# Three per-batch products of a fused attention and expert kernel, placed on GpSimd between the halves of a scatter

**Profiler page.** One profiled execution on the slowest core, in us unless ns is written; L12 is line 12 of the kernel. 1 busy time (PEld: TensorE's weight loads), 2 busy tenths in 40 slices (PEclk: granted clock), 3 DMA queues, 4 the chain that ended last, 5 costly groups with the idle time before them and its releaser, 6 DMA issues.

```text
span 357.1 us, 8118 instructions
## 1 busy us (share of the span) xinstructions
PE 313.1 (88%) x2239; PEld 270.8 (76%) x2239; DVE 250.8 (70%) x828; ACT 242.3 (68%) x552; POOL 163.7 (46%) x208
## 2 busy tenths in 40 slices
PE   7878999898998998979989898995899999999900
PEld 7347596694885957948759898985899999999900
DVE  2558989899899978797798755378633453433395
ACT  5796896987977879879577666773465565665500
POOL 5000000632704507237054058748888886576750
PEclk9889999999999999999999999999999999999965
DMA  6794000100100101001001322322533433231678
GB/s 170 187 414 177 0 2 1 32 31 3 53 7 19 47 0 37 25 7 54 2 24 37 91 65 82 84 49 66 148 107 84 105 85 82 70 82 36 233 235 271
DMA packets 26475, 29.49 MB, mean 83 GB/s; under 512 B 4101, under 2 KB 21040, under 8 KB 26176
## 3 DMA queue, kind: packets, MB, share of 16 engines
q1 hardware_dynamic: 22112, 20.51, 19.1%
q0 software_dynamic: 4320, 8.47, 7.3%
HBM read 17.20 MB, written 12.22 MB: 82 GB/s over the span
## 4 chain that ended last, share of the span: by engine, by line
PE 53%; DVE 26%; issue 8%; ACT 4%; DMA 2%; POOL 2%; DVEq 1%; POOLq 0%; ACTq 0%; SPq 0%
PE ps L1409 14%; PE ps L1265 6%; PE ps L1323 4%; PE ps L1395 3%; PE ps L1397 3%; PE ps L1396 3%; PE ps L1299 2%; PE ps L1238 2%; DVE O L914 2%; PE ps L1314 2%; DVE Ms L909 2%; PE ps L1381 2%; PE ps L1273 2%; DVE PT L879 2%; DVE Cum L812 2%
## 5 line engine op out<-in xcount | busy, mean ns | idle before, releaser
L465 POOL DMA_INDIRECT expert_rows<-HR,SlotI x64 | 69.9, 1092 | 21.6 <-issue 21.3
L453 POOL TENSOR_TENSOR PadP<-IdRw 128x1 f32<-128x1 f32 x48 | 13.7, 284 | 127.9 <-DVE HR L961 119.5
L1409 PE MATMUL ps<-W,G 128*128 x568 | 69.8, 275 | 0.0
L1409 PEld LDWEIGHTS ps<-W,G 128*128 128x128 f32 x568 | 66.8, 192 | 0.0
L476 POOL DMA_INDIRECT expert_out<-YS,Ids x55 | 57.9, 1052 | 17.1 <-issue 16.6
L1395 PE MATMUL ps<-XThi,W1b 128*128 128x256 f32 x124 | 37.6, 303 | 7.8 <-DVE XTlo L1122 5.5
L677 ACT ACTIVATE G<-ps 128x512 f32<-128x512 f32 x62 | 36.8, 599 | 10.8 <-PE ps L1397 6.9
L1299 PEld LDWEIGHTS ps<-VG,PT 128*128 128x128 f32 x256 | 32.1, 192 | 6.6 <-issue 3.3
L699 ACT ACTIVATE YS<-ps,Ids 128x128 f32<-128x128 f32 x55 | 17.7, 366 | 27.4 <-PE ps L1409 27.4
L1238 PE MATMUL ps<-Wvg,HT 128*128 128x512 f32 x64 | 34.6, 624 | 0.5 <-issue 0.5
L1397 PE MATMUL ps<-XThi,W1b 128*128 128x256 f32 x124 | 34.9, 282 | 0.0
(11 more groups left out here) (223 smaller groups left out, 672.9 us busy)
## 6 DMA issues: line engine op xcount, KB each, us to landing
Y<-expert_out SPq DMA_DIRECT2D x8, 512.0 KB, 5.4
XR<-expert_rows SPq DMA_DIRECT2D x31, 130.0 KB, 2.2
W<-in_w1T SPq DMA_DIRECT2D x1, 2048.0 KB, 10.5
W<-in_w2T SPq DMA_DIRECT2D x1, 2048.0 KB, 14.8
out<-X SPq DMA_DIRECT2D x8, 256.0 KB, 5.3
expert_rows<-PadRow SPq DMA_DIRECT2D x9, 130.0 KB
Gate<-gate_rows SPq DMA_DIRECT2D x1, 1024.0 KB, 4.9
expert_rows<-HR,SlotI POOLq DMA_INDIRECT x64, 2.5
```

The source lines that it names most:

```text
L465: nc.gpsimd.indirect_dma_start(rows_dram, bass.IndirectOffsetOnAxis(ap=SlotI[u][:, k, c:c + 1], axis=0), HR[u][:, k, c, :], None, bounds_c ...
L1409: ins = mm(bank_y(j, r)[:, half * D:(half + 1) * D], G[r % 2][:, k, t], w2, start=(k == 0), stop=(k == KH - 1))
```

**Timings so far.**

| | before |
|---|---|
| time, median of 3 runs | 357.86 us (357.05 to 359.95) |
| the profiled execution | 358.87 us, span 357.1 us |
| busy: PE, DVE, ACT, POOL | 313.1, 250.8, 242.3, 163.7 us |
| chain that ended last | PE 53%, DVE 26%, issue 8%, ACT 4% |
| granted TensorE clock | 0.97 |

**Computes.**

```python
def _gla_scan(q, k, v, g):                      # per batch and head
    def step(S, inp):
        qt, kt, vt, gt = inp
        S = jnp.exp(gt)[:, None] * S + kt[:, None] * vt[None, :]
        return (S, qt @ S)
...
h = _layernorm(x, axis=-1) * (1 + ca) + sa
x = x + ga * _L0_attn_ref(h, Wq, Wk, Wv, Wg, gk_w1, gk_w2, gk_b, Wo, rms_w)
h = _layernorm(x, axis=-1) * (1 + cb) + sb
x = x + gb * _L0_ffn_ref(h, router_w, w1, w2)   # softmax router, top 2 of 8, gelu
```

**Change tried.**

`kt`, `qs` and `wob` go from VectorE's list to GpSimd's, with the same operations on the same tiles. GpSimd's scatter is cut into the first choice's 4 transfers (`sA`) and the second's (`sB`), and in the turn of batch b GpSimd does: `sA` of batch b-2, `kt`, `qs` and `wob` of batch b, `sB` of batch b-2. VectorE's `qe` now waits for the `qs` of the batch before.

```diff
+            def kt(b, u):
+                wait(pool, "khat", b + 1)
+                wait(pool, "fx", 3 * b + 1)
+                for i in range(1, NS):
+                    nc.gpsimd.tensor_tensor(KT[:, :, i * P:i * P + i * SUB].rearrange("p c (j s) -> p c j s", s=SUB), kdiag[:, :, 0:i, :],
+                                    Fe[:, :, i - 1, 0:i].rearrange("p c (j o) -> p c j o", o=1).to_broadcast([P, C, i, SUB]),
+                                    ALU.mult).then_inc(s["koff"], 1)
+            def qs(b, u):
+                wait(pool, "qe", b + 1)
+                wait(pool, "fx", 3 * b + 2)
+                wait(pool, "o_ps", C * b)
+                nc.gpsimd.tensor_tensor(QS[:], QE[:, P:].rearrange("p (c i s) -> p c i s", c=C - 1, i=NS),
...
+            def wob(b, u):
+                wait(pool, "wo_fin", 1)
+                wait(pool, "gate", 16)
+                wait(pool, "at_ps", b)
+                nc.gpsimd.tensor_tensor(WoB[:], Wo[:], Gate[:, b, 0, :].rearrange("p (o d) -> p o d", o=1).to_broadcast([P, 2, D]),
...
+            def scatter(b, u, k):
+                if k == 0:
...
+                    carry_wait()
+                for c in range(C):
+                    nc.gpsimd.indirect_dma_start(
...
-            pipeline(pool, "scatter:0", B - 2, f"scatter:6 0-{HELD - 1} scatter:7 {HELD}-{EB - 1}", early, scatter=scatter)
+            pipeline(pool, "sA:-2 kt:0 qs:0 wob:0 sB:-2", B - 1, (
+                f"sA:5 kt:7 qs:7 wob:7 sB:5 sA:6 sB:6 0-{HELD - 1} sA:7 sB:7 {HELD}-{EB - 1}"), early,
...
             def qe(b, u):
+                wait(dve, "qs", b)
...
-                "qe:0 qs:0 st1:2 kt:0 x2:-1 st2:-1 mk0:0 sta:0 mk1:0 n2:-1 stb:0 wob:0 mk2:0 nb:2 scan:1 fd:1 "
-                "mk3:0 gt0:0 ra:-1 dif:1 rs:-1 gt1:0 ms:0 rd:-1 rc:-1 khat:1 on:0 ke:1"),
+                "qe:0 st1:2 x2:-1 st2:-1 mk0:0 sta:0 mk1:0 n2:-1 stb:0 mk2:0 nb:2 scan:1 fd:1 mk3:0 gt0:0 ra:-1 "
+                "dif:1 rs:-1 gt1:0 ms:0 rd:-1 rc:-1 khat:1 on:0 ke:1"),
```

More of the change, by code:

```diff
@@ L453, in carry_wait @@
                 nc.gpsimd.tensor_tensor(PadP[:], IdRw[:, 0:1], IdRw[:, 0:1], ALU.mult).then_inc(s["held"], 1)
[L455 to L467, removed]
+            kdiag = KT[:].rearrange("p c (i w) -> p c i w", w=P + SUB)[:, :, :, 0:SUB]
@@ new lines, in kt @@
+            def kt(b, u):
[10 more added lines that the diff above has]
+                nc.gpsimd.tensor_tensor(QS[:], QE[:, P:].rearrange("p (c i s) -> p c i s", c=C - 1, i=NS),
+                                Fst[:, 1:, :].rearrange("p c (i o) -> p c i o", o=1).to_broadcast([P, C - 1, NS, SUB]),
+                                ALU.mult).then_inc(s["qs"], 1)
@@ new lines, in wob @@
+            def wob(b, u):
[3 more added lines that the diff above has]
+                nc.gpsimd.tensor_tensor(WoB[:], Wo[:], Gate[:, b, 0, :].rearrange("p (o d) -> p o d", o=1).to_broadcast([P, 2, D]),
+                                ALU.mult).then_inc(s["wo_b"], 1)
+            def scatter(b, u, k):
+                if k == 0:
+                    wait(pool, "held", b + HELD if last(b) else b)
+                    wait(pool, "slotu", b + 1)
+                    wait(pool, "row_h", 2 * b + 2)
+                    wait(pool, "row_id", b + 1)
+                    wait(pool, "w01", b + 1)
+                    carry_wait()
+                for c in range(C):
+                    nc.gpsimd.indirect_dma_start(
+                        rows_dram, bass.IndirectOffsetOnAxis(ap=SlotI[u][:, k, c:c + 1], axis=0), HR[u][:, k, c, :], None,
+                        bounds_check=ROWS - 1, oob_is_err=False).then_inc(s[f"scat{u}"], 16)
@@ L480, in _ @@
             step, early = block_pipeline(nothing, nothing, c)
-            pipeline(pool, "scatter:0", B - 2, f"scatter:6 0-{HELD - 1} scatter:7 {HELD}-{EB - 1}", early, scatter=scatter)
+            pipeline(pool, "sA:-2 kt:0 qs:0 wob:0 sB:-2", B - 1, (
+                f"sA:5 kt:7 qs:7 wob:7 sB:5 sA:6 sB:6 0-{HELD - 1} sA:7 sB:7 {HELD}-{EB - 1}"), early,
+                     sA=part(scatter, 0), sB=part(scatter, 1), kt=kt, qs=qs, wob=wob)
             run_blocks(pool, step)
@@ L841, in khat @@
                                 EK[:].rearrange("p (c i s) -> p c i s", c=C, i=NS), ALU.mult).then_inc(s["khat"], 1)
[L843 to L849, removed]
             def ke(b, u):
@@ L863, in qe @@
                 v.scalar_tensor_tensor(QE[:], bQ[:], float(HK ** -0.5), EQ[:], ALU.mult, ALU.mult).then_inc(s["qe"], 1)
[L865 to L871, removed]
             hm = HeadMask[:].rearrange("p h v -> p (h v)")
@@ L915, in on @@
                                 Ms[:, 1, :].rearrange("p (n o) -> p n o", o=1).to_broadcast([P, C * H, HV]), ALU.mult).then_inc(s["onrm"], 1)
[L917 to L922, removed]
             def x2(b, u):
@@ L1142, in _ @@
             pipeline(dve, (
-                "qe:0 qs:0 st1:2 kt:0 x2:-1 st2:-1 mk0:0 sta:0 mk1:0 n2:-1 stb:0 wob:0 mk2:0 nb:2 scan:1 fd:1 "
-                "mk3:0 gt0:0 ra:-1 dif:1 rs:-1 gt1:0 ms:0 rd:-1 rc:-1 khat:1 on:0 ke:1"),
+                "qe:0 st1:2 x2:-1 st2:-1 mk0:0 sta:0 mk1:0 n2:-1 stb:0 mk2:0 nb:2 scan:1 fd:1 mk3:0 gt0:0 ra:-1 "
+                "dif:1 rs:-1 gt1:0 ms:0 rd:-1 rc:-1 khat:1 on:0 ke:1"),
                      B - 1, (
[L1146 to L1149, removed]
+                "qe:7 table x2:6 st2:6 mk0:7 sta:7 mk1:7 n2:6 stb:7 mk2:7 table1 mk3:7 gt0:7 ra:6 rs:6 gt1:7 "
+                "ms:7 fill rd:6 0 on:7 rc:6 1 took 2 x2:7 st2:7 3 n2:7 4 5 ra:7 rs:7 6 rc:7 rd:7 7 table2 8 "
+                "table3 9 table4 10-15"), early,
+                     st1=st1, nb=nb, scan=scan, dif=dif, fd=fd, khat=khat, ke=ke, qe=qe,
                      mk0=part(mk, 0), mk1=part(mk, 1), mk2=part(mk, 2), mk3=part(mk, 3), sta=sta, stb=stb,
-                     gt0=part(gt, 0), gt1=part(gt, 1), ms=ms, on=on, wob=wob, x2=x2, st2=st2, n2=n2,
+                     gt0=part(gt, 0), gt1=part(gt, 1), ms=ms, on=on, x2=x2, st2=st2, n2=n2,
                      ra=ra, rs=rs, rc=rc, rd=rd)
```

**Effect.**

| | before | after |
|---|---|---|
| time, median | 358.09 us (357.05 to 359.95, 4 runs) | 366.41 us (366.15 to 367.10, 4 runs) |
| profiled execution, its span | 358.87 us, 357.1 us | 367.10 us, 365.4 us |
| busy: PE, DVE, ACT, POOL | 313.1, 250.8, 242.3, 163.7 us | 315.5, 236.1, 242.2, 187.6 us |
| from the start to the first scatter | 63.1 us | 64.25 us |
| the next five turns | 117.6 us | 123.75 us |

The account below looks back on a forecast made before the run. The prediction took one loop through VectorE's router and TensorE's scores to bound the period, so later first scores lengthen it. Six turns x 1.7 = 10.2 us, plus 0.4 us, no credit, gave 368.5 us, range 361.5 to 375.

Parts of the forecast that it names:

- VectorE's relief: Three instructions taken from VectorE (keys and queries 1.06 us together, output weights 0.42 us) were credited with nothing.
- What the queries and weights cost: On GpSimd, queries and weights follow the keys within 1.5 us, are wanted later, and so cost nothing.
- The way to the other side: Behind the scores VectorE sets the pace, keys in time: 0.42 us counts in eight batches, 354.5 us; chance of faster 0.07.
- The size of a turn's loss: In six batches with a scatter ahead of the keys, scores start at 142.4 not 140.74 us: 1.7 us each, 10.2 us.
- the fourth transfer: Last scatter transfer ahead of the keys on GpSimd: estimated to end at 140.1 us, against 140.40 in the earlier trace.
- the three products: GpSimd's keys products of 128, 256 and 384 elements, 768 in all: 1.9 us.
- 637 ns: Time of GpSimd's only earlier elementwise product of this kind, 256 elements; taken as about 2.5 ns per element.
- the hand-overs from transfer to product and from product to scores: Between GpSimd's keys and TensorE's scores: 0.2 us for issue and semaphores, after keys ready near 142.2 us.
- The late half of batch 5's scatter: Second half ends some 4 us later, close to where the expert blocks load their rows: 0.4 us added.

**Why the prediction was right.**

**The cause.** The change made the kernel slower, 358.09 to 366.41 us, because the keys' off-diagonal product came to stand behind four scatter transfers in GpSimd's ordered list, and TensorE's first scores of the batch need it. GpSimd begins those transfers when the router of an earlier batch is done, near the same moment as the keys' diagonal parts become ready; the fourth ended 6.6 us later, the product took 1.78 us more, and TensorE waited 0.96 to 1.42 us in each of six turns, 6.4 us in all. A middle turn grew from 23.46 to 24.67 us. With one transfer taken from ahead of the keys (three in place of four) and all else kept, the middle turn was 23.45 us and the kernel took 358.72 us, beside 357.59 us of the kernel before; with all eight ahead it took 411.02 us. That this order is the cause of the turns' growth, 7.75 of the 8.3 us, is shown.

**What bounds the stage.** The prediction said that TensorE paces the stretch behind the scores and that VectorE's relief is worth nothing. It held: with the queries' and the weights' products on GpSimd and only the keys back on VectorE, the kernel took 357.36 us, ratio 0.9996 (0.9968 to 1.0024), though VectorE had about 1 us less to do in a batch; and with three transfers ahead VectorE was rid of the keys as well, and the middle turn was no shorter than before (23.45 us). In the changed kernel VectorE's wait for the projection grew from 0.56 to 2.13 us in a turn.

**What the queries and weights cost.** Predicted nothing, since they are wanted later than the keys; the run with only the keys back on VectorE bears it out.

**The way to the other side** was that VectorE sets the pace and the keys come in time (354.5 us). The trace shows the contrary: VectorE waited 8.5 us for the scores, after 0.9 us before. In the run with only the keys back on VectorE the keys came in time and the weights were off VectorE, and the 3.4 us of that way did not come.

**The size of a turn's loss is the term that missed.** The prediction had the scores 1.7 us later; they came 1.13 us later (8.56 us after the router's last product began, and not 7.43 us), a middle turn grew by 1.21 us, and the six turns together by 7.75 us and not 10.2 us. Counted the same way, the prediction had the scores at 9.09 us. Of the 0.53 us that it had too much, 0.17 are the fourth transfer (estimated at 140.1 us, 6.79 us after the start of the router's last product; it ended after 6.62 us, as the second transfer fell from 1.33 to 0.97 us and the third from 1.07 to 0.97 us with VectorE's products gone from beside them), 0.12 the three products (1.9 us estimated from one product of 637 ns for 256 elements; 1.78 us measured), and 0.24 the hand-overs from transfer to product and from product to scores. For these the sum held 0.4 us: it put the keys at 142.2 us where its own terms, 140.1 and 1.9, give 142.0, and then added 0.2 us; the trace has 0.01 us ahead of the keys and 0.15 us behind them. The 637 ns themselves were a good price: the product of 256 elements took 633 ns in the mean, those of 128 and 384 elements 426 and 839 ns.

**The late half of batch 5's scatter** (0.4 us in the prediction) cost nothing in the changed kernel. It ended 2.8 us later after its router than before, where some 4 us were predicted, but the rows for the first expert block were there when TensorE came, since the scores' wait had held TensorE back too. The cost does show once that wait is gone: with three transfers ahead TensorE waited 0.9 us for these rows, with the keys ahead of the scatter 1.1 us.

**What the sum did not have.** The changed kernel's profile reaches its first scatter 1.15 us later than that of the kernel before, in a stretch with no scatter ahead of any product. TensorE runs some matmuls there at its lower level: the value and gate projection of two matmuls at 37.04 us took 2.02 us, at 36.48 us in the kernel before 1.08 us. The granted clock from 36 us to the first scatter was 0.94, and 1.00 before. The run with all eight transfers ahead shows the same (2.02 us, and 0.94 from 36 to 64 us); the runs with three transfers ahead, and with the keys ahead of the scatter, do not (1.00 from 36 to 64 us), although these four kernels do the same work in the same order up to the first scatter. So it does not follow from the products on GpSimd. Executions of one kernel differ by as much: the 25 of the kernel before beside these runs took 356.06 to 359.58 us, at mean granted clocks of 0.975 to 0.960. Whether the 1.15 us belong to the changed kernel or to its single profiled execution stays open. It is 1.15 of the 8.3 us (the experts' stage gave 0.6 us back), and it filled part of the gap that the over-sized turns left: 368.5 us were predicted, 366.41 us measured, and that the two lie so close is partly luck.

**What to carry to other kernels.**

An engine that works through one list in order gives a product the lateness of all that stands ahead of it, so count from the event that starts the list to the moment the product is wanted, and put in front only what fits in that slack: here three transfers fit and a fourth, of 1.28 us, did not, a step of 7.7 us (358.72 to 366.41 us) from one place in the list. Taking work off an engine that waits for another in the same turn bought nothing here: the 0.98 us a batch of queries and weights left 357.36 us beside 357.59 us; look first at which wait ends last. A wait on the matmul engine can cost more than its length: 6 us of it, with all eight transfers ahead, brought 1.5 to 2.9 us more in each turn, as the matmuls behind it ran at the lower clock.

**What the runs showed of the hardware.**

- GpSimd and VectorE hindered each other when both multiplied from SBUF. With the keys ahead of the scatter, GpSimd's product of 128 elements took 1312 ns when it began 0.17 us after VectorE's normalisation of O (1.22 us), and in the changed kernel, later in the turn, 424 ns; the next, of 256 elements, took 935 ns and not 631 ns, beside VectorE's KE, which itself took 764 ns and not 550 ns. The Trainium skill, "SBUF — State Buffer", section "SBUF: two separate sides", says that a VectorE operation with two SBUF inputs and a GpSimd operation that reads SBUF contend for one shared port pair, which the first of them holds for the whole instruction. The traces agree: the small product, begun at 111.40 us, ended at 112.71 us, just after VectorE's at 112.45 us.
- Away from such meetings GpSimd's products of two operands took 426, 633 and 839 ns for 128, 256 and 384 elements, and VectorE's of the kernel before 266, 417 and 549 ns: 1.5 to 1.6 times as long.
- The first transfer of a scatter took 1.72 us beside VectorE's O and KE, but 1.01 us with the keys' product ahead of it, which moved it behind them.
